# Attention of a vision tower as one loop over groups of pairs, with the residual as a matrix product and normalization by group

### Which function is being tuned?

```python
def _L0_attn_ref(x, W_qkv, b_qkv, W_proj, b_proj, W_gp, alpha):
    scale = d ** (-0.5)
    qkv = x @ W_qkv + b_qkv
    q, k, v = jnp.split(qkv, 3, axis=-1)
    attn_scores = jnp.einsum('bnd,bmd->bnm', q, k) * scale
    gw = jax.nn.softmax(jax.nn.gelu(v @ W_gp, approximate=False), axis=-1)
    group_weight = jnp.einsum('bng,bmg->bnm', gw, gw)
    attn_scores = jax.nn.softmax(attn_scores * group_weight, axis=-1)
    a = jax.nn.sigmoid(alpha)
    attn_weights = (1.0 - a) * attn_scores + a * group_weight
    out = jnp.einsum('bnm,bmd->bnd', attn_weights, v)
    return out @ W_proj + b_proj
h = _L0_tok_ref(x, ...)                       # h: 64 images, 49 tokens, 192 channels
h = _layernorm(h + _L0_attn_ref(h, ...), axis=-1)
h = _layernorm(h + _L0_ffn_ref(h, ...), axis=-1)
```

### What does the change do?

The three loops and the two passes between them become one loop of ten steps, written out without a hardware loop. In step s the engines work on the queries, scores, gates and values of group s, on the gate products and weights of group s-1 and on the output of group s-2; each engine has a fixed order within a step. The softmaxes and the normalization run on one group at a time, and the buffers shrink to one group (three for the values). WR loses its identity columns (433 to 241). The residual and the projection's bias are two further products that accumulate in PSUM with the output: tokens times RI, which holds the bias and the second half of an identity, and tokens times the identity. ScalarE instead of VectorE copies queries, scores (the scale is now in GM) and outputs out of PSUM. GpSimd normalizes each group as its statistics come, but for two pairs of the last, which VectorE takes. In the setup the weights are copied by two engines.

```diff
+        WR = sb("WR", [EA, 2, RW])
+        RI = sb("RI", [EA, E])
-        VP = sb("VP", [P, PAIRS, 2 * E])
+        VP = sb("VP", [P, 3, GP, E])
+        UB, RB, SB_, GB, TB, WB, OB = 0, 2, 4, 5, 6, 7, 6
...
-        BY_DVE = 27
+        BY_DVE = 2
...
+            done = 0
+            for g in range(STEPS):
+                v = mv[:, group(g), 1:2]
+                pool.wait_ge(stat, g + 1)
+                pool.tensor_tensor(v, v, eps[:, :, 0:1], ALU.add).then_inc(rstd, 1)
+                pool.wait_ge(rstd, 2 * g + 1)
+                pool.tensor_tensor(v, v, eps[:, :, 1:2], ALU.pow).then_inc(rstd, 1)
+                pool.wait_ge(rstd, 2 * g + 2)
+                for k in range(BY_DVE if g == STEPS - 1 else 0, GP):
+                    normalized(pool, GP * g + k).then_inc(normed, 1)
+                    done += 1
+                pool.wait_ge(normed, done)
...
+            def gates_and_values(g):
+                pe.wait_ge(wr_cp, 2)
+                wait(pe, vp_cp, g)
+                for k in range(GP):
+                    lo = RW * (k % 2)
                     for rows, h in HK:
+                        ins = mm(ps[:, RB + k // 2, lo:lo + RW], XT[rows, h, GP * g + k, :], WR[rows, h, :], start=(h == 0), stop=(h == 1))
+                ins.then_inc(r_mm, 1)
...
+            def outputs(g):
+                pe.wait_ge(bt_cp, g + 1)
+                pe.wait_ge(gt_cp, min(g + 2, STEPS))
+                pe.wait_ge(vp_cp, g + 1)
+                if g == 0:
+                    pe.wait_ge(par, 16 * 2)
                 for k in range(GP):
+                    j, lo = GP * g + k, E * (k % 2)
+                    to = ps[:, OB + k // 2, :]
+                    mm(to[:, lo:lo + E], XT[0:EA, 1, j, :], RI[:, :], start=True, stop=False)
+                    mm(to[:, lo:lo + EH], XT[0:EH, 0, j, :], ident[0:EH, 0:EH], start=False, stop=False)
+                    ins = mm(to[:, lo:lo + E], BT[:, k, :], VP[:, g % 3, k, :], start=False, stop=True)
+                ins.then_inc(o_mm, 1)
...
+            for s in range(STEPS + 2):
+                if s < STEPS:
+                    queries(s)
+                if 1 <= s <= STEPS:
+                    gates_turned(s - 1)
+                if s >= 2:
+                    weights_turned(s - 2)
+                if s < STEPS:
+                    gates_and_values(s)
+                if 1 <= s <= STEPS:
+                    gate_products(s - 1)
+                if s >= 2:
+                    outputs(s - 2)
+                if s < STEPS:
+                    scores(s)
...
+            def gate_gelu(g):
+                act.wait_ge(r_mm, g + 1)
+                wait(act, soft1, g)
+                v = ps[:, RB:RB + 2, 0:2 * RW].rearrange("p b (k n) -> p b k n", k=2)[:, :, :, 0:KG]
+                act.activation(GA[:, :, :].rearrange("p (b k) n -> p b k n", b=2), v, ACT.Gelu).then_inc(glu, 1)
+            def values_out(g):
+                wait(act, o_mm, g - 2)
+                v = ps[:, RB:RB + 2, 0:2 * RW].rearrange("p b (k n) -> p b k n", k=2)[:, :, :, KG:RW]
+                act.activation(VP[:, g % 3, :, :].rearrange("p (b k) n -> p b k n", b=2), v, ACT.Copy).then_inc(vp_cp, 1)
+            def weights_exp(g):
+                act.wait_ge(sub2, g + 1)
+                act.activation(SC[:, :, :], SC[:, :, :], ACT.Exp).then_inc(exp2, 1)
+            def gates_exp(g):
+                act.wait_ge(sub1, g + 1)
+                act.activation(GA[:, :, :], GA[:, :, :], ACT.Exp).then_inc(exp1, 1)
+            def outputs_out(g):
+                act.wait_ge(o_mm, g + 1)
+                act.activation(Y1[:, group(g), :].rearrange("p (b k) d -> p b k d", b=2),
+                               ps[:, OB:OB + 2, 0:2 * E].rearrange("p b (k d) -> p b k d", k=2), ACT.Copy).then_inc(y_cp, 1)
...
+            for s in range(STEPS + 2):
+                if s < STEPS:
+                    queries_out(s)
+                    gate_gelu(s)
+                if 1 <= s <= STEPS:
+                    weights_exp(s - 1)
+                if s < STEPS:
+                    gates_exp(s)
+                    values_out(s)
+                if s >= 2:
+                    outputs_out(s - 2)
+                if s < STEPS:
+                    scores_out(s)
...
+            def weights_lowered(g):
                 dve.wait_ge(gg_mm, g + 1)
+                dve.wait_ge(ss_cp, g + 1)
+                wait(dve, soft2, g)
+                dve.tensor_tensor(SC[:, :, :], SS[:, :, :], products(g), ALU.mult).then_inc(prod, 1)
+                dve.wait_ge(prod, g + 1)
+                step(dve.tensor_reduce(red[:, 0], SC[:, :, :], AX_X, ALU.max))
+                dve.tensor_tensor(SC[:, :, :], SC[:, :, :], wide(red[:, 0]), ALU.subtract).then_inc(sub2, 1)
...
+            def weights_mixed(g):
+                dve.wait_ge(exp2, g + 1)
+                if g == 0:
+                    dve.wait_ge(sig, 2)
+                step(dve.tensor_reduce(red[:, 2], SC[:, :, :], AX_X, ALU.add))
+                step(dve.reciprocal(red[:, 2], red[:, 2]))
+                step(dve.tensor_scalar(red[:, 2], red[:, 2], al[:, 2:3], None, ALU.mult))
+                step(dve.tensor_tensor(SC[:, :, :], SC[:, :, :], wide(red[:, 2]), ALU.mult))
+                wait(dve, bt_mm, g)
+                for i, rows in enumerate(IMG):
+                    ins = dve.scalar_tensor_tensor(out=BD[rows, :, SLOT * i:SLOT * i + KG], in0=products(g)[rows], scalar=al[rows, 1:2],
+                                                   in1=SC[rows, :, :], op0=ALU.mult, op1=ALU.add)
+                ins.then_inc(soft2, 1)
...
+            def gates_scaled(g):
+                dve.wait_ge(exp1, g + 1)
+                step(dve.tensor_reduce(red[:, 3], GA[:, :, :], AX_X, ALU.add))
+                step(dve.reciprocal(red[:, 3], red[:, 3]))
+                wait(dve, gt_mm, g)
+                dve.tensor_tensor(BG[:, :, 0:KG], GA[:, :, :], wide(red[:, 3]), ALU.mult).then_inc(soft1, 1)
...
+            def statistics(g):
                 dve.wait_ge(y_cp, g + 1)
                 for k in range(GP):
+                    ins = dve.bn_stats(st[:, k, :], Y1[:, GP * g + k, :])
+                step(ins)
                 dve.memset(scratch[:, :], 0.0)
                 for k in range(GP):
+                    ins = dve.bn_aggr(mv[:, GP * g + k, :], st[:, k, :])
                 ins.then_inc(stat, 1)
+                dve.wait_ge(stat, g + 1)
...
+            for s in range(STEPS + 2):
+                if 1 <= s <= STEPS:
+                    gates_turned_out(s - 1)
+                if s >= 2:
+                    weights_turned_out(s - 2)
+                if 1 <= s <= STEPS:
+                    weights_lowered(s - 1)
+                if s < STEPS:
+                    gates_lowered(s)
+                if 1 <= s <= STEPS:
+                    weights_mixed(s - 1)
+                if s < STEPS:
+                    gates_scaled(s)
+                if s >= 2:
+                    statistics(s - 2)
+            dve.wait_ge(rstd, 2 * STEPS)
+            for k in range(BY_DVE):
+                ins = normalized(dve, PAIRS - GP + k)
             step(ins)
```

More of the change, by code:

```diff
@@ L779, in attention_phase @@
     EA = EH + 1
+    RW = KG + E
     HK = ((slice(0, EH), 0), (slice(0, EA), 1))
+    IMG = (slice(0, SLOT), slice(SLOT, P))
     with ExitStack() as ctx:
@@ L791, in attention_phase @@
         GM = sb("GM", [EA, 2, E + 1])
-        WR = sb("WR", [EA, 2, KG + 2 * E])
-        XP = sb("XP", [EA, 2, GP, P])
+        WR = sb("WR", [EA, 2, RW])
+        RI = sb("RI", [EA, E])
         UT = sb("UT", [EA, 2, GP, P])
-        VP = sb("VP", [P, PAIRS, 2 * E])
[L796 to L802, removed]
+        VP = sb("VP", [P, 3, GP, E])
+        GA = sb("GA", [P, GP, KG])
+        SS = sb("SS", [P, GP, KG])
+        SC = sb("SC", [P, GP, KG])
+        BG = sb("BG", [P, GP, SLOT])
+        GT = sb("GT", [SLOT, GP, P])
         BD = sb("BD", [P, GP, P])
         BT = sb("BT", [P, GP, P])
+        red = sb("red", [P, 4, GP])
+        al = sb("al", [P, 3])
         st = sb("st", [P, GP, 6])
-        ms = sb("ms", [P, GP, 2])
-        yb = sb("yb", [P, GP, E])
         scratch = sb("scratch", [P, 1])
         mv = sb("mv", [P, PAIRS, 2])
-        eps = sb("eps", [P, PAIRS, 2])
+        eps = sb("eps", [P, GP, 2])
         ps = ctx.enter_context(nc.psum_tensor("psa", [P, 8, 512], F32))
+        UB, RB, SB_, GB, TB, WB, OB = 0, 2, 4, 5, 6, 7, 6
         par = sem("a_par")
-        prep = sem("a_prep")
+        zero = sem("a_zero")
         tr = sem("a_tr")
-        zero = sem("a_zero")
-        xp = sem("a_xp")
-        r_mm = sem("a_r_mm")
+        wq_cp = sem("a_wq_cp")
+        wk_cp = sem("a_wk_cp")
+        gm_mm = sem("a_gm_mm")
+        gm_cp = sem("a_gm_cp")
+        wr_mm = sem("a_wr_mm")
+        wr_cp = sem("a_wr_cp")
+        sig = sem("a_sig")
         u_mm = sem("a_u_mm")
         u_cp = sem("a_u_cp")
+        r_mm = sem("a_r_mm")
+        glu = sem("a_glu")
+        vp_cp = sem("a_vp_cp")
```

(218 more changed lines are left out.)

36 lines of the change are left out of this document (1 added, 35 removed).

### What did one profiled run look like?

One profiled execution on the slowest core, in us unless ns is written; L12 is line 12 of the kernel. 1 busy time (PEld: TensorE's weight loads), 2 busy tenths in 40 slices (PEclk: granted clock), 3 DMA queues, 4 the chain that ended last, 5 costly groups with the idle time before them and its releaser, 6 DMA issues.

```text
span 2561.4 us, 54097 instructions
## 1 busy us (share of the span) xinstructions
PE 2336.7 (91%) x20387; PEld 1582.6 (62%) x20387; DVE 1302.8 (51%) x3188; ACT 1152.2 (45%) x1701; POOL 138.2 (5%) x241
## 2 busy tenths in 40 slices
PE   2899999999998843599999999999999999999998
PEld 1455555455554432477777777777777777777776
DVE  5443344433531354555555555555555555555554
ACT  0354555555552301454454454544544545445443
POOL 4000000000000002000000000000000000000000
PEclk9999999999998955799999999999999999999999
DMA  5899899889760002100000000000000000000000
GB/s 28 113 141 127 125 128 138 123 126 126 123 111 1 0 0 66 44 2 2 2 1 2 1 1 2 1 1 2 1 1 2 1 2 1 1 2 1 1 2 3
DMA packets 67605, 99.85 MB, mean 39 GB/s; under 512 B 45873, under 2 KB 53586, under 8 KB 67487
## 3 DMA queue, kind: packets, MB, share of 16 engines
q1 hardware_dynamic: 56664, 97.87, 25.8%
q10 hardware_dynamic: 10825, 0.31, 0.7%
HBM read 18.58 MB, written 2.41 MB: 8 GB/s over the span
## 4 chain that ended last, share of the span: by engine, by line
PE 50%; ACT 6%; issue 2%; DVE 1%; SPq 0%; DMA 0%; ACTq 0%; POOL 0%; POOLq 0%; DVEq 0%
PE psf L1436 13%; PE psf L1426 11%; PE psf L1469 9%; PE psf L1450 7%; PE psf L1461 3%; PE psf L1442 2%; ACT L1525 2%; ACT L1520 2%; ACT C L1517 1%; PE psf L1466 1%; PE psf L1475 1%; ACT HF L1525 1%; PE psf L1478 1%; DVE ZT L1621 1%; SPq L1336 0%
## 5 line engine op out<-in xcount | busy, mean ns | idle before, releaser
L1525 ACT ACTIVATE HF<-psf 128x768 f32<-128x768 f32 x512 | 387.1, 808 | 258.3 <-PE psf L1426 258.0
L1436 PE MATMUL psf<-HF,CT 128*64 128x384 f32 x2048 | 386.8, 499 | 0.4 <-DVE YT L1591 0.3
L1426 PE MATMUL psf<-R,FD 64*128 64x384 f32 x3072 | 339.3, 352 | 7.8 <-ACT HF L1525 7.8
L1469 PEld LDWEIGHTS psf<-FW,YT 128*128 128x128 f32 (+1 forms) x1280 | 211.8, 189 | 135.2 <-issue 133.2
L1469 PE MATMUL psf<-FW,YT 128*128 128x384 f32 (+1 forms) x1280 | 292.8, 358 | 1.8 <-DVE LT L1607 1.8
L1450 PE MATMUL psf<-FW,ZT 128*128 128x192 f32 x1536 | 291.9, 325 | 0.7 <-DVE ZT L1621 0.7
L1426 PEld LDWEIGHTS psf<-R,FD 64*128 64x128 f32 x3072 | 256.7, 185 | 53.0 <-issue 37.2
L572 DVE SCALAR_TENSOR_TENSOR GQ<-ps,TQB,GQ 128x512 f32<-128x512 f32 x147 | 101.6, 745 | 367.3 <-PE ps L678 360.1
L1618 DVE COPY ZS<-psf 128x384 f32<-128x384 f32 x256 | 142.6, 557 | 237.6 <-PE psf L1436 236.3
L1582 DVE TENSOR_TENSOR R<-psf,R 128x384 fp32r<-128x384 f32 x256 | 142.8, 558 | 236.4 <-ACT R L1511 233.2
L1450 PEld LDWEIGHTS psf<-FW,ZT 128*128 128x128 f32 x1536 | 259.1, 189 | 2.7 <-issue 1.8
(11 more groups left out here) (251 smaller groups left out, 2629.1 us busy)
## 6 DMA issues: line engine op xcount, KB each, us to landing
GQ<-G SPq DMA_DIRECT2D x196, 192.0 KB, 5.2
DQ<-D SPq DMA_DIRECT2D x100, 192.0 KB, 7.2
DQ<-Y SPq DMA_DIRECT2D x96, 192.0 KB, 7.4
X<-in_x SPq DMA_DIRECT2D x42, 224.0 KB, 8.2
out_tokens<-fo SPq DMA_DIRECT2D x64, 36.8 KB
FW<-in_fw SPq DMA_DIRECT2D x1, 2304.0 KB, 14.5
X<-in_x SPq DMA_DIRECT2D x72, 14.0 KB, 8.5
C<-in_fw SPq DMA_DIRECT2D x2, 384.0 KB
```

What stands on the lines that cost most here:

```text
L1426: ins = mm(ps[:, HB + 2 * c + img, 0:HH], D[IMG[img], e % 2, pd, P * c:P * c + P], R[IMG[img], e % 2, pr, cols], start=(n == 0), stop=(n = ...
L1436: ins = mm(ps[IMG[img], ZB, 0:HH], CT[:, i // 2 % 2, c, IMG[img]], HF[:, 2 * (i % 2) + c, img, :], start=(c == 0), stop=(c == 1))
L1469: ins = mm(b[:, 0:HH], YT[0:rows, s, py, :], W1[0:rows, pw, HH * i:HH * i + HH], start=(n == 0), stop=(n == 4))
L1525: act.activation(HF[:, 2 * (i % 2) + c, :, :], ps[:, HB + 2 * c:HB + 2 * c + 2, 0:HH], ACT.Gelu_apprx_tanh).then_inc(h_act, 1)
```

### How long did it take before?

| | |
|---|---|
| time, median of 3 runs (lowest to highest) | 2563.7 us (2562.53 to 2568.74) |
| profiled execution: its own time, and its span | 2563.26 us, 2561.4 us |
| busy share: TensorE (PE), VectorE (DVE), ScalarE (ACT), GpSimd (POOL) | 91%, 51%, 45%, 5% |
| granted TensorE clock over the span | 0.959 |
| same clock at 866 to 879.5, 879.5 to 953, 963 to 981, 981 to 1000 us | 1.00, 0.62, 0.66, 0.50 |
| TensorE busy at 879.5 to 953 us | 34.52 of 73.50 us |

### Faster or slower?

The edit saved 3.8% of the run time.

The kernel takes 2466.37 us, median of 4 runs (2460.64 to 2472.01), against 2564.56 for the kernel before: a ratio of 0.9615, 95% interval 0.959 to 0.964, or 98 us less. The profiled execution has a span of 2465.0 us.

What follows compares the result with a forecast made beforehand. Only the attention phase changes, from a serial relay to steps set by TensorE at 14.0 us: setup 10, first steps 12 and 9, six full steps 84, drain 21, together 136 instead of 220.6; 2480 us expected, range 2466 to 2498.

Steps and rivals of the forecast that it cites:

- TensorE sets the step: Full step of the attention loop: TensorE needs 14.0 us; ScalarE, estimated at 7, and VectorE, at 8, fit inside.
- the in-order queues could hold one another: Attention loop: a step costs the three engines' sum, 29 us, time about 2606 us; called unlikely, slower given 0.03.
- The forecast saving: Attention phase: 136 us instead of 220.6, so 84 less.
- setup 10 forecast: Setup of the attention phase, ahead of the steps: put at 10 us.
- first step 12: Step 0 of the staggered loop, at its start: put at 12 us.
- second 9: Step 1 of the staggered loop: put at 9 us.
- six full steps 84: Middle of the loop, six full steps: 84 us together, at 14.0 us of TensorE work each.
- drain (the two steps at the end) 21: Phase end: two steps at a falling clock, output copy, statistics and the last two pairs on GpSimd, 21 us together.
- its own prices for the first step's three products: TensorE work in a full step: queries 3.4 us, gates and values 3.3, scores 1.2.
- the price of the outputs: Full step, outputs with the residual as products: 24 TensorE instructions at 0.19 us, 4.6 us.
- The step's other terms: TensorE in a full step besides outputs: queries 3.4 us, gates and values 3.3, scores 1.2, transposes and gate products about 1.5.

### Why was the forecast right in direction and mechanism, and too small?

The change takes 98 us off a kernel of 2564.56 us, and the cause is the overlap: while TensorE works on one group of pairs, the other engines work on two others. With the same instructions ordered one group after the other, the body of the attention phase (first query product to last statistics) takes 195.6 us; with three groups beside each other 112.5; in the kernel before it took 192.4. So without the overlap the cheaper work gains nothing on the body, and the order alone makes the 83 us between 195.6 and 112.5. A group costs 23.89 us in the one order and 13.16 in the other; of the 10.73 us between them, 7.38 are TensorE's waits for the softmaxes and copies and 3.35 longer busy time, mostly at a lower granted clock (0.79 against 1.00 over the group). What each cheaper piece is worth inside the overlap was measured for one alone, the residual: its products cost 2.2 us a step, about what the narrower gate and value product saves (3.4 us instead of 5.9 a group).

The other 19 us of the phase's 99 are its two ends. The tail gives 10.9: normalization by group leaves only the last four pairs to do behind the last statistics; with the normalization put back behind the loop, that tail was 15.0 us instead of 4.2 and the steps were the same. The setup gives 8.1: with VectorE alone copying the turned weights and the empty instructions of the kernel before both put back, it was 10.5 us instead of 4.97; the remaining 2.6 us to the 13.1 of the kernel before no run isolates, and there VectorE copied for 2.5 us behind the last product of the setup while TensorE waited.

- **That TensorE sets the step** was forecast and is shown: without the residual products a full step, in which three groups are at work, fell from 13.16 to 10.96 us, and TensorE was busy for all of it both times. ScalarE's two table loads a step, 1.28 us each, hide.
- **That the in-order queues could hold one another**, so that a step cost 29 us, did not happen: of the six full steps only the first has a product that waits, for 0.24 us. Even with one group after the other a group takes 23.89 us.
- **The forecast saving was too small**: the sum gave 136 us for the phase, 84 saved, against 121.6 and 99. The time, 2466.37 us, lies on the forecast's lower edge of 2466; the measured ratio times the 2563.7 us from which the forecast started gives 2465.0. Term by term: setup 10 forecast and 4.97 measured; first step 12 and 7.9, second 9 and 9.0; six full steps 84 and 79.4; drain (the two steps at the end) 21 and 20.3.
- **The step that failed is the price of the setup and of the first step**, 22 us forecast against 12.9 measured: both were put far above what the full clock gives, and TensorE's clock was at 1.00 there. The forecast shows no working for the 10 and the 12; its own prices for the first step's three products at the full clock (3.4, 3.3 and 1.2) make 7.9, which is what was measured. In the kernel before TensorE waits 1.77 us between its transposes and its products while VectorE makes six copies alone, and the products run at 0.50; the change splits the copies between two engines and products begin after 0.38 us, at 1.00. With VectorE making all six copies again, the clock fell to 0.50, the setup took 9.43 us and the first two steps 18.9 instead of 16.9. That is 6.5 us of the 14 missed, 1.4 of them the wait itself. A longer pause ahead of the transposes, 2.10 instead of 1.17 us, did not lower the clock. The first step took 9.9 us even with the fallen clock; why the forecast put 12 stays open.
- **The mis-sized full step** is the price of the outputs: 24 instructions at 0.19 us, 4.6 us, forecast from a mean of products of 192 columns; measured 3.7 (846.14 to 849.85 us), as eight of them stream only 96 columns and take 0.10 us each (the start of the identity product to the next, 0.19 to 0.20 us for two). Each of these eight loads weights for 0.19 us, but loads overlap with products, so the load is no floor here. The step's other terms held within about 0.1 us. The six steps together came out 4.6 us below the forecast.
- **The drain's size was partly luck**: the forecast put 21 us "at a falling clock", and in the profiled execution the clock stayed at 1.00 until 904 us and the drain took 20.3. In three other runs, where the clock fell to 0.7 to 0.8, it took 22.0.

The Trainium skill, in "TensorE: Matmul & The Clock Gate", section "What's actually happening", says that the throttled clock is the default and that activity releases it. The trace agrees on the activity: 0.50 to 0.66 in the relay of the kernel before, 1.00 in the dense steps. The Trainium skill, in "ScalarE: Activation LUTs", section "What ACT_TABLE_LOAD costs", puts a switch of tables at about 2.66 us, 1283 ns of load and a drain of about 1380 ns. The load agrees (1.28 us), the drain does not show: in the run with one group after the other the load began 0.02 us after the Gelu, and the Exp 0.02 us after the load. The measurement decides.

### What carries over to other kernels?

Where a phase is a relay of short rounds, count each engine's busy time per round: here the largest of them (TensorE's 13.16 us, beside 7.19, 6.55 and 5.24 of the others), and not the sum, is what the loop over staggered groups cost, and only the engine that sets it is worth trimming then. Price a stage at the clock that its new neighbours will leave it, and not at the clock of the old trace. Put what can run per group, such as a normalization, inside the loop, for behind it all of it is paid.

### What did the runs show of the hardware that was not expected?

In the setup, a wait of 1.77 us between two short bursts of TensorE (1.2 us of transposes, then the products) ended with the granted clock at 0.50, in both runs in which VectorE alone made the copies and in the kernel before, while a pause of 2.10 us ahead of the first burst, with a wait of only 0.39 us behind it, left it at 1.00. The length of a wait alone does not decide it: with one group after the other, a wait of 2.00 us behind 8 us of dense products left the clock at 1.00 from the third group on, while behind the same wait in the second group it was 0.53. Whether the clock falls in the drain differs between executions of nearly the same instructions: with it at 1.00 until 904 us the drain took 20.3 us, with it at 0.7 to 0.8 in three other runs about 22.0. GpSimd's power function took 5.47 us on 128x32 elements and 1.03 us on 128x4: the eight small pieces together take longer (8.3 us), but all except the last one are done beside other work.
